# A graph layer: 35 pairs of gathered columns on TensorE in place of 31 groups of two, and node tiles of 128 rows

### What is the reference?

```python
ea = edge_attr @ W_edge.T + b_edge
msg = relu(x[src] + ea)
aggr = segment_sum(msg, dst, num_segments=6250)
h = (1.0 + eps) * x + aggr
h = relu(h @ W1.T + b1) @ W2.T + b2
out = layernorm(x + h, eps=1e-05)
```

### What was edited?

The code is rewritten around a list of 35 chunks, `paired`, two or three chunks apart (3 to 96): of each, TensorE gathers columns 6 and 7, so 70 columns, and GpSimd gathers 712. The 49 blocks of a pair are cut into slices, two for each chunk step since the pair before: one after the turning, one after the projection. The one-hots have 49 buffers in place of 14; VectorE takes and offsets the next pair's indices in the step before they are used. The one-hot of `dst` has two buffers and is made one step earlier. The node part works on 49 tiles of 128 rows, one in every other step, and takes `x` from the copy kept in on-chip memory, which is now laid out by tiles. The last chunk's first four columns signal apart from its last two. The diff is cut to its core, and the helpers that only rename are left out.

```diff
-GROUP = 3
 TAKEN = 2
+PAIRS = 35
 PIECES = 3
-ONEHOTS = 14
+BATCH = 7
 LN_EPS = 1e-5
...
+    FIRST_PAIR = 3
+    paired = [FIRST_PAIR + (i * (LAST - 1 - FIRST_PAIR)) // (PAIRS - 1) for i in range(PAIRS)]
+    pair_of = {t: i for i, t in enumerate(paired)}
+    assert len(pair_of) == PAIRS
+
+
+
+    after_turn, after_project = {}, {}
+    for i, c in enumerate(paired):
+        begin = paired[i - 1] if i else 0
+        parts = 2 * (c - begin)
+        cut = [TILES * n // parts for n in range(parts + 1)]
+        for n in range(parts):
+            (after_project if n % 2 else after_turn)[begin + n // 2] = (i, cut[n], cut[n + 1])
...
     def pooled(t):
 
-        return 6 if t == CHUNKS - 1 else (K - 1 if GROUP <= t < GROUP * GROUPS and sided(t) else K)
...
+        return KL if t == LAST else (K - TAKEN if t in pair_of else K)
...
+    def node_of(t):
+
+        if t >= LAST:
+            return TILES - 2 + (t - LAST)
+        return t // 2 - 2 if t >= 4 and t % 2 == 0 else None
...
-        hot = [sb(f"hot{j}", [P, TAKEN, P], BF16) for j in range(ONEHOTS)]
-        pieces = sb("pieces", [P, XT + 1, PIECES, F], BF16)
+        side_off = [sb(f"side_off{m}", [P, TAKEN, P], I16) for m in range(2)]
+        hots = sb("hots", [P, TILES, TAKEN, P], BF16)
+        pieces = sb("pieces", [P, TILES, PIECES, F], BF16)
...
-        dst_rel = sb("dst_rel", [P, K])
-        onehot = sb("onehot", [P, K, W])
+        onehot = [sb(f"onehot{m}", [P, K, W]) for m in range(2)]
         sums_t = sb("sums_t", [F, NB * W])
-        x_rows = sb("x_rows", [P, XT, F])
-        x_rest = sb("x_rest", [P, F])
+        x_rows = sb("x_rows", [P, TILES, F])
...
+                if u in pair_of:
+                    sp.wait_ge(side_taken, pair_of[u] + 1)
+                load_src(t)
...
+                for k in range(pooled(t)):
+                    landed = last_gathered if t == LAST and k < HALF else gathered[s]
...
-            x_by_row = x[0:P * XT, :].rearrange("(p j) f -> p j f", j=XT)
+            x_by_tile = x[0:P * XT, :].rearrange("(j p) f -> p j f", p=P)
             for j in range(PARTS):
-                act.dma_start(x_rows[:, j * PART:j * PART + PART, :], x_by_row[:, j * PART:j * PART + PART, :]
+                act.dma_start(x_rows[:, j * PART:j * PART + PART, :], x_by_tile[:, j * PART:j * PART + PART, :]
...
-            def load_x(v, j, node):
-                if since(v, 2):
-                    act.wait_ge(res_ready, v - 1)
-                    act.sem_inc(act_steps, 1)
-                act.dma_start(x_win[j][:], x[bass.ds(node, W), :]).then_inc(x_win_loaded[j], 16)
...
+            def make_hots(blocks):
+
+                i, low, high = blocks
+                dve.wait_ge(side_offset, i + 1)
+                if i >= 1:
+                    dve.wait_ge(hot_summed, (i - 1) * TILES + high)
+                for b in range(low, high):
+                    at = tile_rows(b)
+                    nc.vector.tensor_scalar(hots[0:at, b, :, :], side_off[i % 2][0:at, :, :], float(P * b), None,
+                                            ALU.is_equal).then_inc(hot_made, 1)
...
+            def join_side(i):
+
+                dve.wait_ge(hot_summed, (i + 1) * TILES)
+                nc.vector.tensor_reduce(
+                    x_src[:, paired[i] % SLOTS, K - TAKEN:K, :],
+                    side_ps[:, :, 0:PIECES * F].rearrange("p c (h f) -> p c f h", f=F), AX_X, ALU.add
+                ).then_inc(side_ready, 1)
...
+            def one_window(t):
+
+                j, before = node_of(t), node_of(t - 1)
+                begun = begun_at(t)
+                if t >= 1:
+                    node = dve.value_load(chunk_base_i[0:1, t - 1:t], min_val=0, max_val=TAIL)
+                if begun is not None:
+                    take_side(begun)
+                if t < CHUNKS:
+                    take_dst(t, chunk_base[:, t:t + 1], dst_rel[t % 2])
+                    if t >= 2:
                         dve.wait_ge(window_summed, t - 1)
-                    dve.wait_ge(dst_taken, t + 0)
-                    make_onehot(t - 1)
-                if r == 0 and grouped(group):
-                    offset_side(group)
-                if grouped(group):
-                    make_hots(group, s, first_block(r), first_block(r) + BEFORE_ADD[r])
-                if within(t, 0, CHUNKS):
-                    add_chunk(t, s, uses, 1)
-                if grouped(group) and AFTER_ADD[r]:
-                    make_hots(group, s, first_block(r) + BEFORE_ADD[r], first_block(r + 1))
-                if before:
-                    dve.wait_ge(window_summed, t + 0)
-                    if within(t, 2, CHUNKS + 1):
+                    dve.wait_ge(dst_taken, t + 1)
+                    make_onehot(t, t % 2)
+                if before is not None and t < CHUNKS:
+                    norm(before)
+                if t in after_project:
+                    make_hots(after_project[t])
+                if t < LAST:
+                    add_chunk(t, 1)
+                if begun is not None:
+                    offset_side(begun)
+                if t + 1 in after_turn:
+                    make_hots(after_turn[t + 1])
+                if t + 1 in pair_of:
+                    join_side(pair_of[t + 1])
+                if t >= 1:
+                    dve.wait_ge(window_summed, t)
+                    if t >= 2:
                         dve.wait_ge(window_added, t - 1)
                     add_window(node)
...
+            def sum_hots(blocks):
+
+                i, low, high = blocks
+                for b in range(low, high):
+                    if b == 0 and i >= 1:
+                        pe.wait_ge(side_ready, i)
+                    if (b - low) % BATCH == 0:
+                        pe.wait_ge(hot_made, i * TILES + min(b + BATCH, high))
+                    at = tile_rows(b)
+                    for c in range(TAKEN):
+                        last = nc.tensor.matmul(side_ps[:, c, 0:PIECES * F], hots[0:at, b, c, :],
+                                                pieces[0:at, b, :, :], start=(b == 0), stop=(b == XT))
+                    last.then_inc(hot_summed, 1)
...
+                if t < CHUNKS:
+                    project(t)
...
+            def one_window(t):
+
+                messages(t, 1)
+                j = node_of(t)
+                if j is not None and t < LAST:
+                    pe.wait_ge(window_added, summed_by(j))
+                    pe.wait_ge(onehot_made, t + 1)
+                    hidden(j)
+                if t in after_project:
+                    sum_hots(after_project[t])
+                if t >= 1:
+                    pe.wait_ge(relued, 2 * t - 1 if t == CHUNKS else 2 * t)
+                    if t >= 2:
+                        pe.wait_ge(window_added, t - 1)
+                    pe.wait_ge(onehot_made, t)
+                    pe.wait_ge(side_offset, offsets_by(t))
+                    sum_window(t - 1, onehot[(t - 1) % 2])
+                if t >= LAST:
+                    pe.wait_ge(window_added, summed_by(j))
+                    pe.wait_ge(onehot_made, CHUNKS)
+                    hidden(j)
+                if j is not None:
+                    output(j)
...
```

More of the change, by code:

```diff
@@ L34, in build_gnn @@
     CHUNKS = FULL + 1
[L35 to L38, removed]
+    LAST = CHUNKS - 1
+    assert PL * KL == REST and PL <= P and PL % 16 == 0 and CHUNKS <= P and CHUNKS % 2 == 0
     XT = N // P
     XREST = N - P * XT
+    TILES = XT + 1
     XGROUPS = XT // HALF
[L42 to L47, removed]
     SPLIT = 4
@@ L66, in since @@
[L66 to L72, removed]
-    def pooled(t):
-        return 6 if t == CHUNKS - 1 else (K - 1 if GROUP <= t < GROUP * GROUPS and sided(t) else K)
[L78 to L127, removed]
+    assert XREST > 0 and XGROUPS * HALF == XT and XT % SPLIT == 0 and PART % SPLIT == 0 and PART * PARTS == XT
@@ new lines, in shape_of, with uses, gathered_by, begun_at @@
+    def shape_of(t):
+        return (PL, KL) if t == LAST else (P, K)
+    def pooled(t):
+        return KL if t == LAST else (K - TAKEN if t in pair_of else K)
+    def uses(t):
+        return t // SLOTS + 1
+    def gathered_by(t):
+        return 16 * sum(pooled(u) for u in range(t % SLOTS, t + 1, SLOTS)) - (16 * HALF if t == LAST else 0)
+    def begun_at(t):
+        return pair_of[t + 1] + 1 if t + 1 in pair_of and pair_of[t + 1] + 1 < PAIRS else None
+    def offsets_by(t):
+        return 1 + sum(1 for u in range(t + 1) if begun_at(u) is not None)
@@ L186, in build_gnn @@
         eps1_col = sb("eps1_col", [F, 1])
[L188 to L196, removed]
+        hid_t = sb("hid_t", [F + 1, P])
+        res = [sb(f"res{m}", [P, F]) for m in range(2)]
+        stats = sb("stats", [P, 6])
+        mean_var = [sb(f"mean_var{m}", [P, 2]) for m in range(2)]
+        ln_eps = sb("ln_eps", [P, 1])
+        std = [sb(f"std{m}", [P, 1]) for m in range(2)]
+        rstd = [sb(f"rstd{m}", [P, 1]) for m in range(2)]
```

(265 more changed lines are left out.)

451 lines of the change are left out of this document (190 added, 261 removed).

### What does the profiler show before the change?

How to read it: one execution, slowest core, us unless ns; L and a number is a source line. 1 busy time by engine, 2 the same in 40 slices (tenths; PEclk the granted TensorE clock), 3 DMA queues, 4 the chain that set the end, 5 groups by cost and what they waited for, 6 DMA issues and landing times.

```text
span 943.9 us, 24347 instructions
## 1 busy us (share of the span) xinstructions
PE 838.2 (89%) x7458; PEld 744.5 (79%) x7458; DVE 635.2 (67%) x2684; ACT 251.9 (27%) x603; POOL 687.7 (73%) x729
## 2 busy tenths in 40 slices
PE   4299999999999999999999999999999999999984
PEld 2187888888888888888888888888888888888873
DVE  7756666667666666767666676666667676666753
ACT  4122222323222232322223232222323222232331
POOL 7777777777777777777777777777777777777730
PEclk9589999999999999999999999999999999999997
DMA  8133434344343434434343443434344343434410
GB/s 257 38 79 81 99 84 101 83 101 99 84 101 81 100 82 101 99 85 101 83 102 83 101 99 84 101 83 102 83 101 98 85 101 83 101 82 101 94 35 16
DMA packets 101169, 86.70 MB, mean 92 GB/s; under 512 B 76386, under 2 KB 76386, under 8 KB 101044
## 3 DMA queue, kind: packets, MB, share of 16 engines
q0 software_dynamic: 23040, 35.40, 18.1%
q1 hardware_dynamic: 54688, 39.60, 15.3%
q10 hardware_dynamic: 23316, 10.15, 4.3%
HBM read 81.46 MB, written 3.61 MB: 90 GB/s over the span
## 4 chain that ended last, share of the span: by engine, by line
PE 76%; DVE 16%; issue 5%; DVEq 1%; DMA 1%; ACT 0%; ACTq 0%
PE side_ps L822 40%; PE win L856 14%; PE ep L803 13%; PE tp L791 6%; DVE hot L607 3%; DVE side_off L586 1%; PE node_ps L830 1%; DVE x_src L592 1%; PE node_ps L862 1%; DVE y L663 1%; DVE stats L652 1%; DVE res L648 1%; DVE dst_rel L617 1%; DVE left L532 1%; DVE left L528 1%
## 5 line engine op out<-in xcount | busy, mean ns | idle before, releaser
L357 POOL DMA_INDIRECT x_src<-in_x,src_idx x720 | 686.9, 954 | 220.3 <-issue 217.9
L822 PE MATMUL side_ps<-pieces,hot 128*128 128x288 bf16 (+1 forms) x3038 | 401.6, 288 | 29.8 <-DVE hot L607 29.7
L822 PEld LDWEIGHTS side_ps<-pieces,hot 128*128 128x128 bf16 (+1 forms) x3038 | 295.3, 98 | 104.8 <-DVE hot L607 34.8
L607 DVE TENSOR_SCALAR hot<-side_off 128x256 bf16<-128x256 int16 x1488 | 235.7, 247 | 4.7 <-PE side_ps L822 3.6
L803 PE MATMUL ep<-w_edge_t,attr_t 97*128 97x96 f32 x1564 | 190.0, 275 | 5.2 <-ACT attr_t L410 5.2
L803 PEld LDWEIGHTS ep<-w_edge_t,attr_t 97*128 97x128 f32 x1564 | 184.6, 193 | 8.0 <-ACT attr_t L410 6.4
L629 DVE TENSOR_TENSOR sums_t<-sums_t,win 96x96 f32 x98 | 24.6, 251 | 213.5 <-PE win L856 213.5
L432 ACT ACTIVATE std<-mean_var,ln_eps 96x1 f32<-96x1 f32 x98 | 28.9, 295 | 489.3 <-DVE mean_var L655 489.3
L856 PE MATMUL win<-onehot,msg 128*96 128x96 f32 x1564 | 149.6, 249 | 0.0
L856 PEld LDWEIGHTS win<-onehot,msg 128*96 128x96 f32 x1564 | 145.1, 166 | 2.4
L410 ACT ACTIVATE attr_t<-tp 96x512 f32<-96x512 f32 x196 | 103.6, 576 | 33.0 <-PE tp L791 33.0
(11 more groups left out here) (65 smaller groups left out, 299.4 us busy)
## 6 DMA issues: line engine op xcount, KB each, us to landing
attr<-in_edge_attr SPq DMA_DIRECT2D x97, 384.0 KB
x_src<-in_x,src_idx POOLq DMA_INDIRECT x720
x_win<-in_x ACTq DMA_DIRECT2D x98, 36.0 KB
out<-y ACTq DMA_DIRECT2D x98, 36.0 KB
x_rows<-in_x ACTq DMA_DIRECT2D x4, 576.0 KB, 7.1
src_idx<-in_src SPq DMA_DIRECT2D x97, 4.0 KB
dst_idx<-in_dst SPq DMA_DIRECT2D x97, 4.0 KB
side_idx<-in_src SPq DMA_DIRECT2D x31, 12.0 KB
```

What stands on the lines that cost most here:

```text
L357: nc.gpsimd.indirect_dma_start(out=x_src[0:pc, s, k, :], out_offset=None, in_=x, in_offset=bass.IndirectOffsetOnAxis(ap=src_idx[s][0:pc, k ...
L607: nc.vector.tensor_scalar(to[:], side_off[:], float(b), None, ALU.is_equal).then_inc(hot_made, 1)
L822: last = nc.tensor.matmul(side_ps[:, c, 0:PIECES * F], hot[hot_slot(s, b)][0:at, c, :], pieces[0:at, b, :, :], start=(b == 0), stop=(b == XT))
```

### How long did it take before?

| what | value |
|---|---|
| time, median of 3 (range) | 944.44 us (944.34 to 947.45) |
| profiled execution: its own time / its span | 945.69 us / 943.9 us |
| busy, share of the span: TensorE, VectorE, ScalarE, GpSimd | 89%, 67%, 27%, 73% |
| granted TensorE clock, mean | 0.977 |
| first transposition of edge features starts at | 43.92 us |
| last normalised rows written by VectorE, start and length | 937.54 us, 0.32 us |
| GpSimd gathers: count, busy, mean of one, idle before them | 720, 686.9 us, 954 ns, 220.3 us |
| matmuls of the one-hot gather: count, busy, idle before them | 3038, 401.6 us, 29.8 us |

### What did the forecast say?

The prediction took GpSimd's gathers and TensorE to be full at once, both through at about 900 us, with 16 us behind the last gather. It gave 918 us, range 909 to 935 us.

### What happened to the run time?

Faster: a run takes 1.6% less time than it did.

The kernel after takes 930.80 us (median of 4 runs, 930.42 to 931.31), the kernel before 945.68 us (median of 4, 944.34 to 947.45). The ratio is 0.9842, 95% interval 0.9821 to 0.9863: 1.6% less. The profiled execution took 930.78 us, 1.8 us more than its span of 929.0 us.

What follows compares the result with a forecast made beforehand.

Steps and rivals of the forecast that it cites:

- GpSimd's 712 gathers end at about 899 us: GpSimd, never held up, issues 712 gathers at 1.258 us each and ends some 10 us earlier than before.
- A gather matmul takes 0.1225 us and 35 pairs cost 48 us more than 31 groups: On TensorE, 35 pairs of 98 gather matmuls make 420 us, 48 us more than 31 groups.
- The node work's 15 us: Node work on half as many tiles was estimated to give back 15 us.
- Both waits on VectorE should nearly vanish, since indices are taken and one-hots made a step ahead: TensorE's two waits at the start of each group, 57 us in all, nearly vanish through work ahead into own buffers.
- TensorE and GpSimd are through at about 900 us: Both engines end at about 900 us: GpSimd at about 899 us, TensorE at about 894 us plus small remaining waits.
- TensorE's own work was put at 850 us: TensorE, with nodes and widening, needs some 850 us from 44 us on, so until about 894 us.
- The drain takes 16 us behind the last gather: At the kernel's end, landing, sum, node tiles and store take 16 us; about 35 us followed GpSimd's last gather before.
- That gives 918 us: Forecast time of the whole kernel, 2.8% less; faster by over 0.5% was given a chance of 0.90.
- The other side: VectorE's new order makes TensorE wait 0.7 us a step, about 952 us: VectorE's order delays TensorE 0.7 us a step, the added 48 us go unpaid, about 952 us; slower given 0.06.
- Loading x by rows of 384 bytes may start the chunks later: At the kernel's start, loading `x` in such rows may delay the first chunks by some us.

### Why the prediction came out as it did

The direction and the range held: 918 us was forecast in a range of 909 to 935 us, 930.8 us was measured. The gain was about half of the forecast one, 14.9 us in place of 27.7.

**The main cause of the measured gain** is that TensorE, which sets the end in both kernels, waits less for VectorE. Before, it stood idle for 57.1 us in the stretch in which it also gathers columns: 29.7 us for the first one-hots of each group, 27.4 us for the indices of each group. After, 21.0 us are left, and the wait on the one-hots is gone. This outweighs the rise of its busy time, 25.1 us: four more pairs of columns cost 48 us, and the halved node work, a higher clock and the rest gave part of that back. That the order of VectorE's work does it is shown by putting one slice back: with the first one-hots of a pair made behind the window sum, TensorE waits 29.7 us for them again and the kernel takes 965.3 us, 34.5 us more. More buffers without the new order do not do it: the kernel before with 49 one-hot buffers still waits 29.0 us for them and takes 942.2 us.

Two other parts helped to pay for the added columns. The node tiles of 128 rows were not run by themselves; two node matmuls of 96 rows take 0.17 us from start to start in the dense stretch and two of 128 rows 0.22 us, 196 and 98 times, so I estimate that they gave back some 12 us. The clock gave some 4 us more, by an estimate from the granted clock between 48 and 90 us: before it was 0.50 up to 52 us, 0.79 up to 56 us and as low as 0.85 from 72 to 80 us, and after 0.97 up to 52 us and 1.00 from there on.

**Point by point.**

- *GpSimd's 712 gathers end at about 899 us.* Right: 897.02 us. But this is not where the gain came from. With 34 pairs GpSimd has two gathers more, and the kernel is 7.5 us shorter (923.3 us).
- *A gather matmul takes 0.1225 us and 35 pairs cost 48 us more than 31 groups.* Right: the pieces of the chain have the same 1.96 us for 16 as before. The same goes for turning, projecting and summing. The node work's 15 us came to some 12 us, by the estimate above.
- *Both waits on VectorE should nearly vanish, since indices are taken and one-hots made a step ahead.* This step failed for one of the two. The one-hots are made ahead, but the indices are taken at the head of VectorE's step, behind the window sum and a register load. The timeline of the kernel after shows it (start, length, engine, line, operation; in brackets the idle time before):

```profile
869.36 1.04 PE L720 MATMUL tp<-ident,attr 128*96 128x128 f32 x8
869.66 0.25 DVE L570 TENSOR_TENSOR sums_t<-sums_t,win_ps 96x96 f32 x1 [1.55 <-PE win_ps L765]
...
870.38 0.17 DVE L496 CAST side_f<-src_idx 128x2 f32<-128x2 int32 x1 [0.47 <-issue]
...
870.70 0.40 PE L741 MATMUL win_ps<-ident,side_f 128*128 128x128 f32 x2 [0.30 <-DVE side_f L496]
```

  VectorE's window sum ends at 869.91 us, 0.47 us pass, in which the kernel has only a register load, and the take ends at 870.55 us, when TensorE has finished turning and can only wait. 21.0 us in the dense stretch are lost in this way. With the take moved ahead of the window sum the wait was gone and the kernel took 921.9 us, 8.9 us less; the rest was held back by GpSimd's gathers. So what the order of VectorE's step costs had to be followed for each of its instructions, not for the group.
- *TensorE and GpSimd are through at about 900 us.* TensorE ended its last step with gather work at 903.27 us, 3.3 us later. That this is so near is partly luck, as two terms missed by more and against each other. TensorE's own work was put at 850 us and was 839.3 us (busy time from 43.00 to 903.27 us), some 11 us less; its waits were left some 6 us and took 21.0 us, 15 us more. The start came 1 us earlier than the 44 us assumed.
- *The drain takes 16 us behind the last gather.* This term was mis-sized: it is 25.7 us (903.27 to 929.0 us), and counted from GpSimd's last gather 32 us. Two steps without gather work are left, and then a row of single dependent steps. In the chain of the kernel after:

```profile
906.63 1.37 PE win_ps L765 x16
...
911.29 1.37 PE win_ps L765 x16
...
913.10 0.47 PE node_ps L774 x2
...
915.84 0.06 DVE y L598
...
916.39 0.26 DVE msg L534
...
917.25 2.25 PE win_ps L765 x12
...
919.93 0.68 PE node_ps L774 x2
...
923.21 0.33 DVE y L598
```

  The last chunk's sum (`msg`) stands behind the whole node tile 47 in VectorE's order, though its data had long landed, and TensorE's last 12 sums take 2.25 us where 16 took 1.37 us: TensorE had stood idle for 2.78 us ahead of them, the granted clock fell from 1.00 to 0.50 in that time (0.73 from 915.0 to 915.5 us), and it was 0.50 from 917.2 to 920 us. The Trainium skill (TensorE: Matmul & The Clock Gate, Part 1: The HAM clock gate) names 1.2 GHz for an idle and 2.4 GHz for a busy TensorE; the trace agrees, with 1.00 from 903 to 910 us, busy for 5.67 of 7 us, and 0.50 from 920 us on, busy for 1.27 of 9 us.
- *That gives 918 us.* The forecast's own terms, 900 + 16 us, add up to 916 us; it names none for the 2 us more up to 918 us. The measured time is 1.8 us above the span in both kernels (930.78 against 929.0 us after), which may be what they stand for. Added to 916 us, the 3.3 us, the 9.7 us of the drain and these 1.8 us make the 930.8 us.
- *The other side: VectorE's new order makes TensorE wait 0.7 us a step, about 952 us.* It did not come: 21.0 us over 96 steps are 0.2 us a step. Its sum does not come out either, as 0.7 us over 98 steps are 69 us and not the 34 us between 918 and 952 us, and the waits before were 0.6 us a step (57.1 us over 93). But it lay close, as moving one slice of one-hots by a few instructions brought 34.5 us.
- *Loading x by rows of 384 bytes may start the chunks later.* It did not: the first edge chunk began at 43.00 us, in place of 43.92 us before.

**Of the 35 pairs themselves:** within the rewritten kernel they are one step too far. With 34 pairs it takes 923.3 us, with 32 pairs 925.4 us, with 35 pairs 930.8 us. With 35, TensorE is the later engine; with 32, VectorE's sums wait 107.4 us for gathers. The prediction had put both engines at 900 us and did not weigh that, past the point where they meet, a pair costs TensorE far more (98 matmuls, 12 us) than it saves GpSimd (two gathers, 2.5 us).

### What carries over to other kernels?

Where a saturated engine waits for a helper at the head of each group, follow the helper's instruction order up to the awaited result, one instruction at a time: making part of the input a step ahead does not help the part that still stands behind the end of the step. When work can be split between two engines, price a unit on each (here 12 us against 2.5 us). Near the point where the two meet, leave the doubtful unit with the engine on which it is cheaper: 35 pairs, one too many for TensorE, cost 7.5 us against 34, and 32 pairs, two too few, about 2 to 4 us. A total that comes out right can hide two terms that miss against each other, so compare term by term. Read the drain from the chain of the last, sparse steps, not as the sum of its operations.

### What did the runs show of the hardware?

GpSimd's gathers are not equally long in kernels that issue the same 712 of them: 952 ns on average in the kernel after, 958 ns with the next pair's indices taken before the window sum, 979 ns with a pair's first one-hots made behind the window sum. Over 712 gathers the last is 19 us more than the first, and GpSimd ended at 916.7 us there. The excess sits in a few long gathers: behind 48 us, 4 took over 1.2 us in the kernel after, and 25, up to 2.45 us, with the one-hots made late, where most take 0.94 us. The long ones run beside VectorE's making of one-hots for 86% and 67% of their time, those under 1 us for 31% and 29%. The two fall together; that the one causes the other was not isolated.

From the issue to the landing of a gather that the end waited for, 2.44 us passed (in the chain of the kernel that takes the indices before the window sum); the median of its 712 gathers is 2.5 us. The Trainium skill (DMA: Bandwidth & Descriptors, Anatomy of one DMA — SWDGE (gpsimd) path) gives a fixed part of about 2.0 us for such a DMA; this trace has somewhat more.

At the head of VectorE's step, where the kernel after has a register load, the engine is idle for some 0.4 to 0.5 us: 28.0 us in all ahead of `dst_rel` (63 times) and 17.7 us ahead of `side_f` (34 times). With the take of the indices moved away from there, the idle time stands ahead of `dst_rel` alone, 43.0 us (95 times), so it belongs to the place and not to the take.
